# Edge lists loaded by chunk and laid out on chip, and a ring of eight list buffers in the attention

## What was changed

Lists for layer 0, layer 1 and the last sum are now loaded chunk by chunk: a partition gets a whole chunk of 16 edges. VectorE spreads it over the edge positions under a mask, TensorE multiplies it with a small constant (`fold.tile`) so that each word lands in the partition of its edge, and the result is copied out of PSUM (by ScalarE in layer 0 and the last sum, by VectorE in layer 1). For the lists by `src` a plane of two words for each edge goes with each staged chunk (`SW` is 336 words where `K * WS` was 304), and `mean_phase` stores it separately in `marks`; `by_src` stays for the attention. In the attention the ring of list buffers holds eight quads where it held four, partly in lent tiles.

```diff
+PLANE = 2 * K
+SW = PLANE + K * WS
+class Fold:
+    def masked(self, nc, out, raw, words, lo, hi, fits):
+        size = [P, hi - lo, CT, K]
+        of = raw.rearrange("p (s w) -> p w s", w=words)[:, lo:hi, :].unsqueeze(2).to_broadcast(size)
+        return nc.vector.tensor_tensor(out.rearrange("p w (c s) -> p w c s", c=CT), of,
+                                       fits[:].unsqueeze(1).unsqueeze(3).to_broadcast(size), ALU.mult)
+def chunks_of(table):
+    return table.rearrange("(g c k) w -> g c (k w)", c=P, k=K)
...
# Dealer.scalar
+            nc.scalar.activation(self.out[r][:, 0:self.plane].rearrange("p (k w) -> p k w", k=K), dealt[:, :, 0:2], ACT.Copy)
...
# sum_deal_phase (layer 0)
-                blocks = tiles_of(sorted_edges, T16)
+                blocks = chunks_of(sorted_edges)
...
-                        sp.wait_ge(summed, pairs_of((k - WORDS + 1) * Q16 - 1))
+                        sp.wait_ge(masking, k - WORDS + 1)
...
+                def take(k):
+                    act.wait_ge(found_ready, k + 1)
+                    if k >= WORDS:
+                        act.wait_ge(summed, pairs_of((k - WORDS + 1) * Q16 - 1))
+                    nc.scalar.activation(index[k % WORDS][:], found[:, 0:T16].unsqueeze(2), ACT.Copy)
+                    nc.scalar.activation(where[k % WORDS][:], found[:, T16:2 * T16].unsqueeze(2), ACT.Copy).then_inc(indexed, 1)
...
-                    nc.vector.scalar_tensor_tensor(index[k % WORDS][:], words[k % WORDS][:, :, 0:1], float(P), words[k % WORDS][:, :, 1:2],
-                                                   ALU.mult, ALU.add).then_inc(indexed, 1)
+                    if k >= 2:
+                        dve.wait_ge(found_ready, k - 1)
+                    fold.masked(nc, masked[k % 2][:], words[k % WORDS][:], WD, 0, 3, fold.fits16).then_inc(masking, 1)
...
+                def find(k, g):
+                    pe.wait_ge(masking, k + 1)
+                    pe.wait_ge(indexed, k)
+                    if g:
+                        pe.wait_ge(deal.move_kept, g)
+                    part = lambda w: masked[k % 2][:, w, :]
+                    nc.tensor.matmul(found[:, 0:T16], part(0), fold.tiles16[:], start=True, stop=False)
+                    nc.tensor.matmul(found[:, 0:T16], part(1), fold.tile16[:], start=False, stop=True)
+                    nc.tensor.matmul(found[:, T16:2 * T16], part(2), fold.tile16[:], start=True, stop=True).then_inc(found_ready, 1)
+                    pe.wait_ge(indexed, k + 1)
...
# mean_phase
-                    sp.dma_start(lists[k % CT, m * P:m * P + n], fetched[k % FETCH][0:n]).then_inc(fetch_stored[k % FETCH], 16)
+                    sp.dma_start(lists[k % CT, m * P:m * P + n], fetched[k % FETCH][0:n, PLANE:]).then_inc(fetch_stored[k % FETCH], 16)
+                    sp.dma_start(planes[k % CT, m * P:m * P + n], fetched[k % FETCH][0:n, 0:PLANE].bitcast(F32)).then_inc(fetch_stored[k % FETCH], 16)
...
# sum_phase (last sum); relation_phase (layer 1) is changed in the same way
-                    sp.dma_start(words[k % 3][:], blocks[k][:, :, 0:3]).then_inc(words_ready[k % 3], 16)
+                    sp.dma_start(pairs[k % WORDS][:], blocks[k]).then_inc(words_ready[k % WORDS], 16)
...
# attend_phase
-        words = [sb(f"words{s}", [P, G, WS], I32) for s in range(2)]
+        AHEAD, SIZE = 8, Q * WS
...
-                for i in range(1, ITERS):
-                    for b in range(4):
-                        sp.wait_ge(scored, i * 4 + (b - 3))
-                        load(i, b)
+                for m in range(HALVES):
+                    if m >= AHEAD:
+                        sp.wait_ge(scored, m - AHEAD + 1)
+                    sp.dma_start(words[m % AHEAD], rows[m]).then_inc(words_ready[m % AHEAD], 16)
```

More of the change, by code:

```diff
@@ L187, in build @@
         lane = sb("lane", [P, 2], BF16)
+        fold = Fold(sb)
         eps = sb("eps", [P, 1])
@@ L347, in _ @@
                 ch.link(nc.gpsimd.memset(eps[:], LN_EPS))
+                ch.link(nc.gpsimd.memset(fold.tile[:], 1.0))
+                keep_where(fold.tile[:], ALU.is_ge, 0.0, 0, [[-CT, T16]])
+                keep_where(fold.tile[:], ALU.is_ge, 0.0, CT - 1, [[CT, T16]], -1)
                 ch.link(nc.gpsimd.memset(lane_bits[:], 0))
@@ L568, in sum_phase @@
         sem = lambda name: own.enter_context(nc.semaphore(f"{tag}_{name}"))
-        words = [sb(f"words{b}", [P, T16, 3], I32) for b in range(3)]
+        WORDS = 4
+        pairs = [sb(f"pairs{b}", [P, PLANE]) for b in range(WORDS)]
+        masked = sb("masked", [P, 2, P])
+        index, where = [sb(f"index{b}", [P, T16, 1], I32) for b in range(WORDS)], [sb(f"where{b}", [P, T16, 1]) for b in range(WORDS)]
+        found = own.enter_context(nc.psum_tensor(f"{tag}_found", [P, 2, T16], F32))
         rows = [sb(f"rows{b}", [P, H, D]) for b in range(RING)]
@@ L575, in sum_phase @@
         laid = sem("laid")
-        words_ready = [sem(f"words_ready{b}") for b in range(3)]
+        words_ready = [sem(f"words_ready{b}") for b in range(WORDS)]
+        masking, found_ready, indexed = sem("masking"), sem("found_ready"), sem("indexed")
         rows_ready = [sem(f"rows_ready{b}") for b in range(RING)]
@@ L584, in _ @@
             def _(sp):
-                blocks = tiles_of(sorted_edges, T16)
+                blocks = marks.rearrange("(g c) w -> g c w", c=P)
                 for k in range(TILES // T16):
-                    if k >= 3:
-                        sp.wait_ge(summed, pairs_of((k - 2) * Q16 - 1))
-                    sp.dma_start(words[k % 3][:], blocks[k][:, :, 0:3]).then_inc(words_ready[k % 3], 16)
+                    if k >= WORDS:
+                        sp.wait_ge(masking, k - WORDS + 1)
+                    sp.dma_start(pairs[k % WORDS][:], blocks[k]).then_inc(words_ready[k % WORDS], 16)
+            @block.scalar
+            def _(act):
+                for k in range(TILES // T16):
+                    act.wait_ge(found_ready, k + 1)
+                    if k >= WORDS:
+                        act.wait_ge(summed, pairs_of((k - WORDS + 1) * Q16 - 1))
+                    nc.scalar.activation(index[k % WORDS][:], found[:, 0, :].unsqueeze(2), ACT.Copy)
+                    nc.scalar.activation(where[k % WORDS][:], found[:, 1, :].unsqueeze(2), ACT.Copy).then_inc(indexed, 1)
             @block.gpsimd
@@ L613, in one_hots, with mask @@
                     if at == 0:
-                        dve.wait_ge(words_ready[k % 3], 16 * (k // 3 + 1))
-                    one_hot(nc, onehot[q % RING][:], iota[:], words[k % 3][:].bitcast(F32)[:, at:at + H, 2:3], H).then_inc(oh_ready, 1)
+                        dve.wait_ge(indexed, k + 1)
+                    one_hot(nc, onehot[q % RING][:], iota[:], where[k % WORDS][:, at:at + H, :], H).then_inc(oh_ready, 1)
+                def mask(k):
+                    dve.wait_ge(words_ready[k % WORDS], 16 * (k // WORDS + 1))
+                    if k:
+                        dve.wait_ge(found_ready, k)
+                    fold.masked(nc, masked[:], pairs[k % WORDS][:], 2, 0, 2, fold.fits).then_inc(masking, 1)
+                for k in range(3):
+                    mask(k)
                 nc.vector.memset(acc[:], 0.0).then_inc(cleared, 1)
@@ L623, in _ @@
                 for q in range(QUADS):
+                    if q % Q16 == 0 and q + 3 * Q16 < QUADS:
+                        mask(q // Q16 + 3)
                     if q + AHEAD < QUADS:
@@ L637, in _, with find @@
             def _(pe):
+                def find(k):
+                    pe.wait_ge(masking, k + 1)
+                    if k:
+                        pe.wait_ge(indexed, k)
+                    for w in range(2):
+                        last = nc.tensor.matmul(found[:, w, :], masked[:, w, :], fold.tile[:], start=True, stop=True)
+                    last.then_inc(found_ready, 1)
+                for k in range(3):
+                    find(k)
                 pe.wait_ge(cleared, 1)
@@ L640, in _ @@
                     b = q % RING
+                    if q % Q16 == 0 and q + 3 * Q16 < QUADS:
+                        find(q // Q16 + 3)
                     pe.wait_ge(oh_ready, q + 1)
@@ L685, in __init__ @@
         self.carry = [wide(f"carry{b}", [P]) for b in range(2)]
-        self.out = [wide(f"out{r}", [K, carried + self.ints]) for r in range(RING)]
+        self.plane = PLANE * self.ints
+        self.out = [wide(f"out{r}", [self.plane + K * (carried + self.ints)]) for r in range(RING)]
         frame = lambda name: sb(name, [BINS, GB, P], BF16)
@@ L738, in spread_out, with rows_out @@
         done.then_inc(self.spread, 1)
+    def rows_out(self, r):
+        return self.out[r][:, self.plane:].rearrange("p (k w) -> p k w", k=K)
     def carried_out(self, r):
-        return self.out[r][:, :, self.ints:]
+        return self.rows_out(r)[:, :, self.ints:]
     def tensor(self, pe, g):
@@ L972, in sum_deal_phase @@
         sb = lambda name, shape, dt=F32: own.enter_context(nc.sbuf_tensor(f"l0_{name}", list(shape), dt))
```

(121 more changed lines are left out.)

91 lines of the change are left out of this document (50 added, 41 removed).

## What the kernel has to compute

```python
# layer 0: mean over edges src -> dst
summed = jax.ops.segment_sum(h[src], dst, N); agg = summed / max(count, 1)
x = x + agg @ W_l.T + b_l + h @ W_r.T
# layer 1: relations (8 types, 2 bases)
w = coeff[etypes]
blocks = [h] + [segment_sum(w[:, b:b+1] * h[src], dst, N) for b in range(2)]
x = x + concat(blocks) @ W + h_bias + h @ loop_weight
# layer 2: attention, rows by src, keys and values by dst (4 heads of 32, 16 edge attributes)
alpha = einsum("ehc,ehc->eh", q[src], k[dst] + edge_attr @ We) / sqrt(32)
ex = exp(alpha - m[src]); out = segment_sum(v[dst] * ex / denom[src], src, N)
x = x + beta * x_skip + (1 - beta) * out
# last sum
x = x + segment_sum(h[dst], src, N)
```

## Baseline

| | before |
|---|---|
| median of 3 runs (range) | 9928.24 us (9927.14 to 9929.6) |
| the profiled execution | 9930.34 us, span 9928.6 us |
| busy, share of the span: GpSimd (POOL) | 6764.6 us, 68% |
| VectorE (DVE) | 6461.2 us, 65% |
| TensorE (PE) | 5943.1 us, 60% |
| ScalarE (ACT) | 2680.1 us, 27% |
| gathers of layer 0, from first to last issue | 1264.2 to 3284.4 us |
| gathers of layer 1 | 3468.3 to 5490.5 us |
| gathers of the attention | 5698.0 to 7774.2 us |
| gathers of the last sum | 7876.2 to 9892.6 us |
| queue of SyncE's transfers: packets | 1,158,840 |

### One profiled run, no edit

The page is one execution under the profiler, slowest core; times in us unless marked ns, Lnnn a source line. Parts: engine busy times, 40 slices in busy tenths (PEclk is TensorE's granted clock), DMA queues, the critical chain, the costliest instruction groups (busy, mean ns, idle before and its releaser), DMA issues. The chain is left out here.

```text
span 9928.6 us, 111907 instructions
## 1 busy us (share of the span) xinstructions
PE 5943.1 (60%) x29027; PEld 4416.2 (44%) x29027; DVE 6461.2 (65%) x14870; ACT 2680.1 (27%) x8519; POOL 6764.6 (68%) x7099
## 2 busy tenths in 40 slices
PE   8844477877877366565565566666666344444443
PEld 2223355555555244444444455555555233333333
DVE  7799978888887366666666576666666633333333
ACT  0023311111111144444444155555555200000000
POOL 0045577777777677777777577777777577777776
PEclk6555599999999577777777799999999655555555
DMA  1000033333333733333332344444444322222223
GB/s 30 0 21 10 10 87 92 90 92 92 92 92 90 159 54 55 55 55 55 55 55 55 63 110 112 111 112 112 111 111 112 60 54 54 54 54 54 54 54 60
DMA packets 1413627, 706.78 MB, mean 71 GB/s; under 512 B 1170036, under 2 KB 1273944, under 8 KB 1412872
## 3 DMA queue, kind: packets, MB, share of 16 engines
q0 software_dynamic: 254160, 559.07, 21.5%
q1 hardware_dynamic: 1158840, 140.57, 10.0%
HBM read 595.05 MB, written 104.05 MB: 70 GB/s over the span
## 5 line engine op out<-in xcount | busy, mean ns | idle before, releaser
L1828 POOL DMA_INDIRECT l_kv<-kv_tab,l_words x1616 | 1573.2, 974 | 504.2 <-issue 456.7
L603 POOL DMA_INDIRECT l_rows<-h_tab,l_words x1616 | 1525.3, 944 | 516.6 <-issue 438.7
L1425 POOL DMA_INDIRECT l_rows<-h_tab,l_index x1616 | 1531.1, 947 | 507.4 <-issue 462.2
L1042 POOL DMA_INDIRECT l_rows<-h_tab,l_index x1616 | 1529.1, 946 | 506.5 <-issue 424.4
L646 PE MATMUL l_sums<-l_onehot,l_rows 128*128 128x128 f32 x3232 | 827.0, 438 | 1295.3 <-issue 1112.0
L1560 PE MATMUL l_sums<-l_weighted,l_rows 128*128 128x256 f32 x3232 | 1181.0, 530 | 654.3 <-issue 537.4
L646 PEld LDWEIGHTS l_sums<-l_onehot,l_rows 128*128 128x128 f32 x3232 | 719.7, 328 | 1402.6 <-issue 1296.2
L634 DVE TENSOR_TENSOR acc<-acc,l_sums 128x128 f32 x1616 | 464.6, 287 | 1324.3 <-PE l_sums L646 1118.5
L1439 ACT ACTIVATE l_weighted<-l_onehot,l_weights 128x128 f32<-128x128 bf16 x3232 | 987.6, 388 | 1110.4 <-DVE l_onehot L554 1078.1
L1560 PEld LDWEIGHTS l_sums<-l_weighted,l_rows 128*128 128x128 f32 x3232 | 814.1, 264 | 822.4 <-issue 564.4
L1487 DVE TENSOR_TENSOR acc<-acc,l_sums 128x256 f32 x1616 | 679.2, 420 | 676.1 <-PE l_sums L1560 521.2
(11 more groups left out here) (339 smaller groups left out, 10250.6 us busy)
## 6 DMA issues: line engine op xcount, KB each, us to landing
staged<-tmp SPq DMA_DIRECT2D x391, 152.0 KB
l_rows<-h_tab,l_index POOLq DMA_INDIRECT x3232
l_kv<-kv_tab,l_words POOLq DMA_INDIRECT x1616
l_rows<-h_tab,l_words POOLq DMA_INDIRECT x1616, 2.5
l_words<-by_src SPq DMA_DIRECT2D x404, 38.0 KB
by_src<-words_src SPq DMA_DIRECT2D x96, 152.0 KB, 3.3
l_attr<-in_edge_attr SPq DMA_DIRECT2D x44, 272.0 KB, 4.8
h_tab<-h SPq DMA_DIRECT2D x21, 448.0 KB, 3.0
```

What stands on the lines that cost most here:

```text
L603: pool.indirect_dma_start(rows[b][:, j, :], None, table, bass.IndirectOffsetOnAxis(ap=words[k % 3][:, at + j, 0:1], axis=0)).then_inc(rows ...
L1042: pool.indirect_dma_start(rows[b][:, j, 0:D], None, table, bass.IndirectOffsetOnAxis(ap=index[q // Q16 % WORDS][:, q % Q16 * H + j, :], ax ...
L1425: pool.indirect_dma_start(rows[b][:, j, :], None, h_tab, bass.IndirectOffsetOnAxis(ap=index[q // Q16 % WORDS][:, q % Q16 * H + j, :], axis ...
L1828: pool.indirect_dma_start(kv[s][:, e, :], None, kv_tab, bass.IndirectOffsetOnAxis(ap=words[s][:, e, 0:1], axis=0)).then_inc(kv_ready[b], 16)
```

## Measured

Run time went up by 2.4%.

| | time | ratio to before (95% interval) |
|---|---|---|
| before | 9927.69 us (9924.39 to 9929.6, 8 runs) | |
| after | 10166.37 us (10160.18 to 10173.02, 8 runs) | 1.0241 (1.0229 to 1.0252) |

What follows compares the result with a forecast made beforehand. The prediction took GpSimd's issuing of gathers to bound every edge pass. Its terms, -12 - 7 - 6 + 3 + 2 + 14 = -6 us, gave 9922 us, range 9880 to 9975.

Steps and rivals of the forecast that it cites:

- What bounds the passes: All edge passes: GpSimd issuing one indirect gather after another sets the time, so cheaper list loads free transfer time not lacking.
- that floor: Edge passes: 2017 us for 1616 gathers, 1.248 us each; layers 0 and 1 within about 20 us, attention 60 us above.
- the new step in layer 0: Steady layer 0 pass, lists through VectorE, TensorE and ScalarE: no term in the sum, only a risk on the slower side.
- the constants: Loading of constants for the added step: a cost of 2 us.
- The way to the slower side: Layer 0: TensorE idles for ScalarE's answer once in four quads, 0.5 us a quad, giving 10,120 us; slower had chance 0.24.
- The ring of eight: Attention: eight list buffers give back some 12 us of the 46.5 us that gathers waited for lists.
- The gathers that last longer than 0.95 us: Attention: gathers of 974 ns for 944 make up the other 48 us above the floor, and nothing shortens them.
- The stage that fetches the lists: Between layers 0 and 1: a second store and a tenth more bytes for 104 chunks cost 12 to 15 us.
- The gains from cheaper loads in layers 0 and 1: Cheaper first loads may save 7 us at layer 1's start, steady loads 6 us more in layers 0 and 1.
- the added step at the start of the last sum: Start of the last sum: passing lists through VectorE, TensorE and ScalarE costs about 3 us.

## Review

### Why the prediction was wrong

**What bounds the passes: right, except for the attention.** The forecast began from GpSimd issuing one gather each 1.248 us, with the passes of layers 0 and 1 close to that floor, so that cheaper list loads free something these passes don't lack. That held. In the last sum, where the lists now come in fewer and larger pieces, the 1616 gathers took 2016.0 us where they had taken 2016.4. The transfer engines' share in the layer 0 pass fell from 0.38 to 0.33 with the mask moved two quads earlier, and no time was won by it (2034.9 us where the kernel before took 2020.2). In the attention GpSimd's gathers alone don't set the time: see below.

**The step that failed: the new step in layer 0 was put at 0 us, and it cost 215.** The sum had terms for the attention, the starts, the constants and the fetching of lists, and none for the way of each list through VectorE, TensorE and ScalarE in the steady layer 0 pass. It put this work at nothing without a reason, though it saw both engines busy for over three quarters of the stretch (1114 and 1138 of 1400 us). The main cause of the slowdown is that TensorE now stands still for 4 us once in four quads, waiting for VectorE's mask (421.5 us in 100 waits, none before), and that its matmuls run at half the clock after each such wait (4.21 us for eight that take 2.21 us). The rings of four buffers don't bridge this: GpSimd finds no free buffer for its next gather and waits up to 3.9 us for the sums (257.7 us in all, before 67.7). With only the mask moved two quads ahead in VectorE's order the pass took 2034.9 us where it had 2235.5 us, and the kernel 9959.8 us where it had 10166.4 us. With TensorE kept at work on useless matmuls during the same wait the matmuls behind it ran at full clock and the pass took 2076.5 us. With the layer 0 lists handled as before it took 2021.8 us.

**The way to the slower side: right in its place, wrong in what was waited for, near in size by luck.** The forecast gave 0.24 to a slower kernel and named TensorE standing idle in this very step, at 0.5 us a quad, with an end at 10,120 us; measured were 0.53 us a quad (215 / 404). But the 0.5 us came from no row, and it blamed the wait for ScalarE's answer. That was 34.4 us in all, and 32.6 us of it stayed when only the mask was moved earlier and the pass was fast again. The wait was for VectorE, ahead of the small matmuls. The order could have been read from the diff and the code: VectorE's mask stood behind the additions of the quad before, which themselves need TensorE's sums of that quad, and TensorE's small matmuls stood ahead of its dealing for the next one. Before, TensorE could do that dealing while VectorE added up. The change made the two engines take turns once in four quads. An average share of busy time doesn't show such a turn. The price of a pause in clock wasn't in the forecast at all.

**The attention: right for the gathers, not for the time.** The ring of eight was to give back 12 us; the gathers went from 2076.2 to 2065.7 us, and the waits for lists (116, up to 4.9 us) are gone. But 8 us of that came back at once: VectorE's last wait for gathered rows ended 16.1 us behind the last issue where it had been 7.9 us, and from the first gather of the attention to the first of the last sum only 3 us were won (2178.2 to 2175.1 us). With the mask moved earlier or TensorE kept at work it was 2176.7 us, and with the layer 0 lists as before 2178.2 us. What holds the rows back was not tried. The gathers that last longer than 0.95 us stayed, 973 ns in the mean, as forecast.

**The stage that fetches the lists: right in what it is, a little less than forecast.** 12 to 15 us were forecast for the second store and the wider rows; from the last gather of layer 0 to the first of layer 1 it came to 14 us more, but only 10 of them between the first and the last of the 104 fetches (138.6 us before, 148.9 us after), where GpSimd's waits for stores went from 16.3 to 31.6 us. Nearly 3 of the other 4 us are the start of layer 1, for which the forecast had a gain.

**The gains from cheaper loads in layers 0 and 1 (7 us at the start, 6 us steady): missed.** Layer 1's gathers took 2025.7 us where they had 2022.2, and the first one waited 17.9 us for VectorE's index where it had been 15.3 us. SyncE does issue its first lists of layer 1 faster (about 0.43 us each, before up to 1.5 us), yet the first gather came no sooner. Up to the first gather of layer 0 it took 3 us more, where 2 us were forecast for constants. The 3 us forecast for the added step at the start of the last sum didn't come: its first gather waited 24.1 us where it had waited 24.6 us. The 7 us more ahead of it are the late end of the attention.

### What to carry to other kernels

When a step is put between two engines of a pipeline, ask where in each engine's program order it stands, and not only how long it takes: a 0.55 us operation behind the additions that need the other engine's last result made the two take turns, and 4 us were lost in each turn. Issue the producer's part some quads ahead: here two quads won back 201 of the 215 us. When TensorE pauses for as long as here, 4 us, count the pause twice, once as it stands and once as the work right behind it at half the clock: here the second part was the larger, 159 of 215 us. And when gathers are issued sooner, look at when their rows are used: of 11 us won in issuing the attention's gathers 3 reached the next pass.

### What the runs showed of the hardware

- After a pause of 4 us the granted clock was 0.50 over the next 5 us of TensorE's work, and 1.00 in the quad after. In the same place 2.84 us of useless matmuls and a pause of 1.30 us left it at full speed: the eight matmuls behind took 2.21 us for 4.21 us. The Trainium skill (TensorE: Matmul & The Clock Gate, section "HAM oscillation — how this bites in real kernels") tells of a kernel whose tiles each start slow after a wait for DMA. This trace agrees for a wait of another kind, one for VectorE, on an engine that wasn't the bottleneck: it was busy 1114 of 1400 us before.
- Loading a list chunk by chunk instead of edge by edge cut the packets on SyncE's queue from 1,158,840 to 397,752 and made the gathers no faster: the last sum's 1616 gathers took 2016.4 and 2016.0 us.
- Useless work made the kernel faster than the same kernel without it: with 12 matmuls of constants in each of TensorE's waits for the mask it took 10000.8 us for 10166.4 us.
- GpSimd can finish issuing gathers earlier without their rows coming earlier: with eight list buffers for four the attention's 1616 gathers were issued in 2065.7 us for 2076.2 us, and VectorE's last wait for rows ended 2081.8 us for 2084.1 us behind the first of them.
